# Second reciprocals behind the next slot's first masked maxima, and five w1 low halves behind the last roots

## What was changed

On VectorE, the reciprocals of tile 1 are issued one slot later, behind the next slot's masked maxima of tile 0: those of slot 1 move from ahead of `c_masked(2, 0)` to behind it, those of slot 2 behind `c_masked(3, 0)`, and so on. For slot 3 this means behind `c_masked(4, 0)`, which stands behind the norms and the scaled keys of the second batch. Those of slot 7 come behind `c_y_stats(0)`. On GpSimd, 9 rather than 14 low halves of w1 are spread over the slots, and the last 5 (units 19 to 23) come behind the last inverse root, ahead of the hidden rows' low halves.

```diff
-W0_EARLY, W0_NEXT, W1_IN_L0, W1_IN_START = 11, 4, 5, 5
+W0_EARLY, W0_NEXT, W1_IN_L0, W1_IN_START, W1_LATE = 11, 4, 5, 5, 5
...
-            rest = list(range(W1_IN_L0 + W1_IN_START, L1.units))
+            rest = list(range(W1_IN_L0 + W1_IN_START, L1.units - W1_LATE))
...
             inverse_root(rs[:, 1, 2:4], mv[:, 2:4, 1], 2, 16).then_inc(r_made, 1)
+            for u in range(L1.units - W1_LATE, L1.units):
+                w1_lo_part(u)
             for u in range(L1.units - 1):
                 h_low(L1, u)
...
                 c_reciprocals(1, 0)
-                c_reciprocals(1, 1)
                 for m in range(SLOTS):
                     first, second, third = beside(m)
                     if m == 3:
...
                         c_reciprocals(5, 0)
-                        c_reciprocals(5, 1)
                         continue
                     if m + AHEAD < SLOTS:
                         c_masked(m + AHEAD, 0)
+                    if m != 3 and m + 1 < SLOTS:
+                        c_reciprocals(m + 1, 1)
                     if m < MIDDLE_BY_ACT and m != 2:
                         c_p_in(m)
...
                     if m == 1:
                         c_norms(1)
-                    if m + AHEAD < SLOTS and m != 2:
-                        c_reciprocals(m + AHEAD, 1)
                     if m == 1:
                         c_p_in(2)
                         scaled_keys(1)
```

## What the kernel has to compute

```python
x = x + jnp.tanh(g_xattn[0]) * _L0_xattn_ref(_layernorm(x), ctx_1024, ...)
x = x + jnp.tanh(g_ffn[0]) * _L0_ffn_ref(_layernorm(x), ...)
x = x + jnp.tanh(g_xattn[1]) * _L1_xattn_ref(ctx_1024, _layernorm(x), ...)   # the stage of the slots
x = x + jnp.tanh(g_ffn[1]) * _L1_ffn_ref(_layernorm(x), ...)                 # uses w1
# in _L1_xattn_ref, after the projections
q = l2norm(q) * q_scale
k = l2norm(k) * k_scale
sim = jnp.where(full_mask, jnp.einsum('bhid,bhjd->bhij', q, k) * SCALE, max_neg)
attn = jax.nn.softmax(sim, axis=-1)
out = jnp.einsum('bhij,bhjd->bhid', attn, v)
return layer_norm(out @ Wo, ln_o_w, ln_o_b)
```

## Baseline

| what | us |
|---|---|
| time, median of 3 runs (lowest to highest) | 210.57 (209.77 to 210.97) |
| span of the profiled execution, slowest core (all cores) | 208.1 (205.8 to 208.1) |
| busy: TensorE, VectorE, ScalarE, GpSimd | 178.5, 135.4, 128.5, 129.0 |
| granted TensorE clock, slowest core (1 is full) | 0.994 |
| first and last masked maximum of the second attention, start | 87.75 and 130.40 |
| last inverse root on GpSimd before the last layer, start and length | 145.45, 0.70 |
| first low half of the last layer's hidden rows on GpSimd, start, and idle time before it | 155.05, 8.90 |

### Profiler output for the unedited kernel

One profiled execution on the slowest core, in us unless ns is written; L12 is line 12 of the kernel. 1 busy time (PEld: TensorE's weight loads), 2 busy tenths in 40 slices (PEclk: granted clock), 3 DMA queues, 4 the chain that ended last, 5 costly groups with the idle time before them and its releaser, 6 DMA issues.

```text
span 208.1 us, 3102 instructions; the slowest of 8 cores (205.8 to 208.1 us)
## 1 busy us (share of the span) xinstructions
PE 178.5 (86%) x955; PEld 129.2 (62%) x955; DVE 135.4 (65%) x361; ACT 128.5 (62%) x285; POOL 129.0 (62%) x148
## 2 busy tenths in 40 slices
PE   0388898789999796999988898799869999999983
PEld 0356776567888444545664575558647788888861
DVE  1529647687657887786875767565588556666562
ACT  3038728999785727698995778831266455454451
POOL 0449974879579775369847499962014955656640
PEclk9999999999999999999999999999999999999997
DMA  5799999800000000000000000000000000000001
GB/s 114 182 246 320 337 316 337 310 27 0 3 2 0 0 0 3 2 2 0 0 3 0 0 0 3 2 0 3 0 0 0 0 5 0 0 0 0 5 0 52
DMA packets 4995, 11.83 MB, mean 57 GB/s; under 512 B 497, under 2 KB 2290, under 8 KB 4850
## 3 DMA queue, kind: packets, MB, share of 16 engines
q1 hardware_dynamic: 4258, 10.07, 15.8%
q0 software_dynamic: 144, 1.18, 1.6%
q10 hardware_dynamic: 576, 0.38, 0.6%
HBM read 11.36 MB, written 0.26 MB: 56 GB/s over the span
## 4 chain that ended last, share of the span: by engine, by line
PE 46%; DVE 20%; ACT 15%; POOL 8%; issue 7%; DMA 2%; POOLq 1%; ACTq 0%; DVEq 0%
PE bank L763 16%; PE bank L775 10%; ACT sc L1224 5%; DVE sc L1632 4%; POOL h_lo L528 4%; PE bank L634 3%; PE bank L956 2%; DMA ctxr<-in_ctx 2%; PE bank L747 2%; PE bank L839 2%; DVE small L1636 2%; ACT sq L1186 2%; POOL rs L516 1%; ACT act_t L1124 1%; ACT h_hi L1134 1%
## 5 line engine op out<-in xcount | busy, mean ns | idle before, releaser
L528 POOL TENSOR_TENSOR h_lo<-h,h_hi 128x512 fp32r<-128x512 f32 x38 | 48.7, 1294 | 32.1 <-ACT h_hi L1134 32.1
L505 POOL TENSOR_TENSOR w_lo<-w_raw,w_hi 128x384 fp32r<-128x384 f32 (+1 forms) x40 | 40.0, 1020 | 9.7 <-DVEq L1608 3.0
L1124 ACT ACTIVATE act_t<-bank 128x512 f32<-128x512 f32 (+2 forms) x42 | 23.9, 578 | 25.3 <-PE bank L763 25.3
L1504 DVE TENSOR_TENSOR h<-act_t,bank 128x512 f32<-128x512 f32 x36 | 24.6, 687 | 22.2 <-ACT act_t L1124 22.1
L536 POOL TENSOR_TENSOR sc<-sc,small 128x320 f32<-128x320 f32 x32 | 22.9, 736 | 13.6 <-DVE small L1643 13.2
L1134 ACT CAST h_hi<-h 128x512 fp32r<-128x512 f32 (+2 forms) x42 | 24.6, 595 | 4.3 <-DVE h L1501 2.0
L763 PE MATMUL bank<-xs_hi,w_hi 128*128 128x512 f32 (+1 forms) x68 | 26.9, 395 | 0.0
L763 PE MATMUL bank<-xs_lo,w_hi 128*128 128x512 f32 (+1 forms) x68 | 26.7, 393 | 0.0
L763 PE MATMUL bank<-xs_hi,w_lo 128*128 128x512 f32 (+1 forms) x68 | 26.7, 393 | 0.0
L1515 DVE TENSOR_TENSOR h<-h,bank 128x512 f32<-128x512 f32 x36 | 24.2, 686 | 3.3 <-DVE h L1504 0.5
L1224 ACT ACTIVATE sc<-sc,small,rqb 128x320 f32<-128x320 f32 x32 | 20.7, 649 | 6.1 <-DVE small L1636 6.1
(11 more groups left out here) (224 smaller groups left out, 347.9 us busy)
## 6 DMA issues: line engine op xcount, KB each, us to landing
w_raw<-in_w SPq DMA_DIRECT2D x7, 576.0 KB, 18.8
w_raw<-in_w SPq DMA_DIRECT2D x8, 384.0 KB, 9.0
sel<-in_sel POOLq DMA_DIRECT2D x1, 1152.0 KB, 11.9
wa_raw<-in_wa SPq DMA_DIRECT2D x2, 384.0 KB, 11.2
w_raw<-in_w SPq DMA_DIRECT2D x1, 573.0 KB, 23.7
x_res<-in_x SPq DMA_DIRECT2D x2, 128.0 KB, 6.3
wA<-in_wA SPq DMA_DIRECT2D x1, 256.0 KB, 4.7
wo<-in_wo SPq DMA_DIRECT2D x1, 256.0 KB, 10.1
```

Source lines behind the costliest of these rows:

```text
L505: return pool.tensor_tensor(lo[:, at:at + width], raw[:, at:at + width], hi[:, at:at + width].bitcast(F32), ALU.subtract)
L528: pool.tensor_tensor(h_lo[0:w, u % HS_BUFS, :], h32[0:w, u % H_BUFS, :], h_hi[0:w, u % HS_BUFS, :].bitcast(F32), ALU.subtract).then_inc(S. ...
L1124: act.activation(act_t[0:w, u % 2, part], a_bank(u)[0:w, part], ACT.Silu).then_inc(S.silu, 1)
L1504: ins_ = dve.tensor_tensor(h, a, b, ALU.mult)
```

## A guess before measuring

No engine full: a wait loop through VectorE, ScalarE and TensorE bounds the slots, a chain of small steps the stretch before the last layer. -2.2 + 1.3 + 1.35 = +0.45, trimmed to +0.3 us: 210.9 us, range 209.4 to 212.3.

## Measured

The kernel now needs 1.2% more time.

The changed kernel takes 212.69 us (median of 6 runs, 212.19 to 213.39) against 209.94 us for the kernel before in the same rounds: 1.0123 times as long, 95% interval 1.0104 to 1.0142, or 2.75 us more. The profiled execution spans 211.6 us on its slowest core, core 6, against 208.1 us before.

The account below looks back on a forecast made before the run.

Parts of the forecast that it names:

- slot 3's loss: Slot 3: later second reciprocal delays GpSimd's products, turn, scores and copies by up to 2.3 us; 1.3 us counted on the path.
- case for the other side: Slot 3's turn hides behind ScalarE's work and the normalisation slips between two low halves, giving 209.0 us.
- The normalisation: Rows' normalisation behind the last root: beside GpSimd's low halves 1.96 us against 0.60, a loss of 1.3 to 1.4 us.
- The gain: Slots 0, 1, 4 and 5: ScalarE's wait of about 0.6 us a slot goes, saving 1.1 us in each pair.
- The relief of GpSimd: Slots: fewer low halves on GpSimd there, claimed to be off the path.

## Afterwards

### Why the prediction was wrong

It forecast 210.9 us, 0.3 us above the kernel before; the kernel took 212.69, 2.75 us above.

In what follows a slot is one batch and two heads of the second attention; its maxima, exponentials and reciprocals come first (for two tiles of latents), then GpSimd's products with the reciprocals, then TensorE's turn of the result.

**The main cause.** The second reciprocal of slot 3 comes some 6 us later than it could. It was issued right after the norms of the second batch, and is now issued behind the first maxima of slot 4, whose scores come much later: as changed it starts 1.03 us behind slot 4's first maximum (114.22 against 113.19 us), and with it put back 5.15 us ahead of it (107.84 against 112.99). GpSimd's products and TensorE's turn of slot 3 hang on it. TensorE stands for 2.2 us, and on 6 of 8 cores the granted clock is then at half for over 3 us, so the turn takes 2.26 to 2.82 us rather than 1.53. With this one reciprocal put back and all else as changed, the kernel took 210.0 us: 2.7 us less, and level with before. The change's gain in the other slots and its second loss, at the last normalisation, are then left, and nearly cancel.

**The step that failed: the size of slot 3's loss.** The prediction said that the turn comes up to 2.3 us later, that ScalarE has other work meanwhile, and counted 1.3 us on the path. It had the mechanism and the delay right: counted from slot 4's first maximum, the first maxima of slot 5 came 2.3 us late on the two cores whose clock stayed up. By slot 5's second tile 1.38 us of it were left there. The rest was taken up as foreseen: before, TensorE waited 0.98 us in slot 3 for ScalarE's copy, which stood behind slot 4's exponentials, and in the changed kernel that wait is gone. The values' products of slot 3, first in the kernel before (core 1, turn at 114.35), then in the changed one (core 2, clock up), with its turn:

```profile
117.59 1.08 PE L956 MATMUL bank<-pcT,v 128*64 128x256 f32 x8 [0.98 <-ACT pcT L1235]
```

```profile
113.40 1.53 PE L942 MATMUL bank<-eye,sc 128*128 128x128 f32 x12 [2.20 <-POOL sc L536]
...
115.75 1.08 PE L958 MATMUL bank<-pcT,v 128*64 128x256 f32 x8
```

But the 1.3 us priced the wait at full clock. The stretch in slots 3 and 4 grew by 2.69 us in the median. With two spare products in the wait, which keep the clock up and shorten no dependence, it grew by 1.38 us, and the kernel took 210.58 us. So the clock that falls in the wait about doubled the price. That 1.3 came so near to the 1.38 at full clock is in part luck, as no row was given for it. The prediction's own figures had the clue to the rest: by them TensorE would stand for about 2.3 us with nothing else in its order to do, and neither its sum nor its case for the other side had a term for the clock.

The Trainium skill, "TensorE: Matmul & The Clock Gate", section "Why this matters for your kernels", warns that TensorE falls back to its slow clock when it idles between bursts of products. The trace agrees: 2.2 us of waiting were followed by the lower level on six cores, and on none when the wait was filled; on the other two the same wait left the clock up.

**The normalisation: right in mechanism, too small by its second half.** The prediction counted 1.35 us for a last normalisation that takes 1.96 rather than 0.60 us beside GpSimd's low halves. That is what came: 1.96 us on every core. But the clock then fell to half on all eight cores, 2 to 3.5 us behind the start of that normalisation, under the products that the gates need, and the stretch from the last normalisation but one to the first gated rows grew by 2.17 us in the median. With the low halves alone moved, the kernel took 211.51 us, 1.6 more than before; there the stretch grew by 1.36 and 1.39 us on the two cores whose clock stayed up, and by 1.86 in the median.

The Trainium skill, "SBUF — State Buffer", section "Who interferes with whom", says that VectorE and GpSimd share a pair of ports, which one instruction holds until its end, and that VectorE's copies and `tensor_scalar` in a two-port mode need it, as does an operation with two inputs from SBUF while GpSimd reads. This case's traces agree: the normalisation went from 0.60 to 1.96 us, and with the low halves held back until it was done, a comparison with both inputs in SBUF went from 0.42 to 1.28, while a reduction beside the same low halves stayed at 0.19.

**The gain: right in sum, wrong in its parts.** The prediction gave 1.1 us to slots 0 and 1 and as much to slots 4 and 5, 2.2 in all; 2.3 came. With slot 3's reciprocal put back, the stretch up to slot 4 was 1.37 us shorter than before (1.64 in the changed kernel), and the stretch from slot 5's maxima to the last normalisation but one 0.68. In the later slots the maxima moved up by 1.6 us at slot 6, but 0.6 of it was lost again by slot 7, as VectorE then waited for scores: the wait had moved from the exponentials to TensorE.

**The relief of GpSimd: called worthless on the path, and it was not.** With the low halves alone moved, the stretch from slot 5's maxima to the last normalisation but one shrank by 0.34 us. With the reciprocals as changed it is worth more: with all 14 low halves back in the slots that stretch took 18.22 us rather than 17.38. VectorE's addition into `x_res` fell beside two low halves and took 1.12 us rather than 0.40, and slot 7's last reciprocal, which the change puts behind it, came later by it.

The sum by stretches: -1.64 up to slot 4, +2.69 in slots 3 and 4, -0.67 to the last normalisation but one, +2.17 to the first gated rows, 0 behind: +2.55 us, against 2.62 from the first maximum to the end and 2.75 in the time. The forecast had -2.2 for the first and third together, +1.3 for slot 3 and +1.35 for the normalisation: nearly all of the miss is the 1.4 and 0.8 us by which the two losses were too small.

### What to carry to other kernels

A reciprocal or any small step that is moved "behind the next piece" moves as far as that piece waits: look for the one place where the next piece is far away, here where one batch ends and the next begins, and keep the old order there. Price every new wait of TensorE twice, once as the wait and once as the products behind it at half clock, and look at all cores, since the slowest one sets the time. Work put into a gap of GpSimd was free here only where VectorE did nothing beside it that needs the shared access: a list of VectorE's instructions in that gap, with their lengths elsewhere beside busy and idle GpSimd, tells it.

### What the hardware showed that was not expected

- In the changed kernel, equal orders of work with an equal wait of 2.20 us left the clock up on two cores and at half on six; the turn took 1.53, 2.26 or 2.82 us. Filling the wait with two products kept it up on all eight.
- Where the clock falls, the loss outlasts the wait: 1.3 us more in slots 3 and 4 behind one wait of 2.2 us.
- When the clock falls matters as much as whether it does. Behind the last normalisation it fell on all eight cores of the changed kernel, 2 to 3.5 us after the normalisation's start, and the stretch to the gated rows took 17.43 us or more. With slot 3's wait filled it fell on five cores only 3.5 to 4 us after that start, and there the stretch took at most 16.93 us.
- VectorE's two normalisations of 128x128 took 1.96 us beside five low halves of GpSimd, the same as beside two of them, and were done while GpSimd still had over half of its five to do: they did not wait for GpSimd to run empty.
- Five low halves took 4.81 us beside the normalisation and 5.05 beside the comparisons, where four took 3.88 us early in the kernel: GpSimd lost little, and VectorE bore nearly all of the collision.
